# The last sixteen steps of a graph attention: who adds each step's sum to its block of nodes

## The chip, the cores and the metric

The kernel runs on one core of a Trainium2 chip. Its engines are TensorE (PE, matrix products; its weight loads are shown as PEld), VectorE (DVE), ScalarE (ACT), GpSimd (POOL) and SyncE (SP). Each takes its instructions in order; between engines, and between instructions of one engine that depend on each other, order is kept by semaphores that an instruction raises when it is done and that another waits for. SBUF is the working memory of 128 partitions, PSUM the memory into which TensorE writes. The metric is the time of one execution on the device in microseconds (us), lower is better.

## The reference, cut to what matters

One layer of graph attention over 6250 nodes and 200000 edges (sorted by receiver), followed by a mixture of eight experts:

```
q, k, v = split(layernorm(x) @ W_qkv.T + b_qkv)          # 8 heads of 32
att     = sum(q[dst] * k[src]) / sqrt(32)                # per edge and head
e       = exp(att - segment_max(att, dst)[dst])
out     = segment_sum(e / segment_sum(e, dst)[dst] * v[src], dst)
x       = x + out @ W_ff.T + b_ff
x       = x + experts(layernorm(x))                      # 2 of 8 per node
```

## The kernel before

The kernel is one program of four phases with a barrier behind each: prepare (q, k, v and the tables of edges), attention, node (normalize the sums, project, route to experts) and experts. The change lies at the end of attention, in `phase_attention`.

**Tiling.** Nodes lie in 49 blocks of 128. The edges, in tiles of 128, make 1664 visits of a tile to a block; two visits of the same block are a step, so there are 832 steps, and eight steps are a batch (104 batches). `core.acc` in SBUF holds for each block 264 columns (W): eight sums of weights and 256 sums of weighted values; before a block's turn its q rows lie there.

**A step.** POOL gathers the k and v rows of two tiles (L795, `kv_ring`). ScalarE makes one-hot matrices of the receivers and TensorE turns them and expands q to the edges (`q_edge`, three PSUM tiles). VectorE multiplies by k into the tile of products `prod` (L811, SBUF, two buffers) and reduces to scores (L820). Once in a batch the running maxima of the segments are found (`maxima` on VectorE, L826 to L867, with transposes on TensorE between its parts, and `copy_ends` on ScalarE), and ScalarE takes the exponentials (`exponentials`, L1096 to L1099; the weights go to PSUM, and also into the ring). Sixteen steps after its scores (`LAG`) a step's values are weighted in place by VectorE (`weigh`, L877: weights from PSUM, values from SBUF) and summed by block by TensorE (`sum_values`).

**The sums of steps 0 to 815.** They are accumulated in one PSUM tile, `total`. After each step ScalarE copies it to the block's place in `acc` (L1074) and multiplies it by `keep` (L1076), which is 0 where the next step is a new block and 1 otherwise. Once in a batch VectorE rescales it by `factor`, as the maximum has moved (L888, L889).

**The sums of steps 816 to 831** (the last two batches, from `TAIL` on). Scores are all done then, so `q_edge` is free: TensorE writes the sum of step r into `q_edge[r % 3]` (L969) and, from the fourth such step, waits until the step three before has been read from there (semaphore `tail_done`). ScalarE's `keep_total` copies `total` to `acc` a last time (L1066, semaphore `handed`) and then returns at once for every later step. VectorE's `add_sum` (L892 to L914) reads the block's number (`value_load`, L897), waits for the product (`mm_done`) and for the add before it, at steps 816 and 824 multiplies the block's sums by `factor` (L907, L910), and then does in one instruction `acc = acc * keep + q_edge` (L913).

**What sets the order.** The order is written out by hand. Each engine's `batch` runs over eight slots n, and the order of the calls in it is the order of that engine's work:

```
VectorE:  product, weigh, rescale, maxima, score, add_sum      # add_sum of step 8B + n - 18
TensorE:  expand_queries, turn_one_hots, maxima, sum_values    # sum_values of step 8B + n - 17
ScalarE:  one_hots_apart, copy_turned, copy_ends, one_hots, keep_total, exponentials
POOL:     the gathers alone
```

Batches 104 to 106 of this loop only drain: at 104 the weighings of 816 to 823 run with the maxima of the last batch, at its slot 7 the exponentials follow, and at 105 the weighings of 824 to 831. Exponentials (slot 7) wait for the weighing of step 823 and for the maxima's transposes; weighing 824 waits for them.

Of the kernel before, what the change touches and what calls it, by code (L numbers as in the profile page):

```python
# [23 lines left out]
ALU = mybir.AluOpType  # L24
# [6 lines left out]
P = 128  # L31
NODES = 6250
EDGES = 200000
D = 256
HEADS = 8
DH = D // HEADS
KC = D // P
BLOCKS = -(-NODES // P)
# [10 lines left out]
BATCHES = VISITS // BATCH  # L49
STEPS = BATCH // 2  # L50
DEPTH = 3
RING_STEPS = DEPTH * STEPS
LAG = 2 * STEPS
W = HEADS + D
# [662 lines left out]
def has(B, n, off):  # L717

    return B is None or 0 <= STEPS * B + n + off < STEPS * BATCHES

def phase_attention(nc, core, d):

    SPAN = HEADS * (BATCH + 1)
    with ExitStack() as st:
# [7 lines left out]
        prod = sb("a_prod", [P, 2, 2 * D], F32)  # L733
# [8 lines left out]
        factor = sb("a_factor", [P, DEPTH, HEADS], F32)  # L742

        tp = [ps(f"a_tp{i}", [P, 512], F32) for i in range(2)]
        q_edge = [ps(f"a_q_edge{i}", [P, 2 * D], F32) for i in range(3)]
# [9 lines left out]

        apart, onehot_done, tp_done, onehotT_done, q_edge_done, prod_done, att_done, pv_done, mm_done = (
            core.sem("a_" + n) for n in ("apart", "onehot", "tp", "onehotT", "q_edge", "prod", "att", "pv", "mm"))
        kept, handed, tail_done = core.sem("a_kept"), core.sem("a_handed"), core.sem("a_tail")
        TAIL = STEPS * (BATCHES - 2)
        turned, segmax_done, ends_turned, ends_done, carry_done, carried, diff_scans, diff_done, diff_turned = (  # L760
            core.sem("a_" + n) for n in ("turned", "segmax", "ends_turned", "ends", "carry", "carried", "diff_scans",
# [1 line left out]
        p_ready, p_done, own, scaled = (core.sem("a_" + n) for n in ("p_ready", "p", "own", "scaled"))  # L763
# [3 lines left out]
        with nc.Block() as block:  # L767
# [17 lines left out]
            @block.gpsimd  # L785
            def _(pool):
                def batch(at, rounds, c, B):
                    if not has(B, 0, 0):
                        return
                    need(pool, meta_in[c], 16 * (rounds + 1))  # L790
                    for n in range(STEPS):
                        slot = c * STEPS + n
                        need(pool, mm_done, at(STEPS, n - RING_STEPS + 1))
                        for u in range(2):
                            pool.indirect_dma_start(  # L795
                                kv_ring[:, 2 * slot + u, :], None, d["kv_table"],
                                bass.IndirectOffsetOnAxis(ap=meta[:, c, 2 * n + u:2 * n + u + 1], axis=0)).then_inc(row_in[slot], 16)

                for B in range(BATCHES):
                    batch(lambda k, off=0, B=B: k * B + off, B // DEPTH, B % DEPTH, B)  # L800

            @block.vector
            def _(dve):
# [85 lines left out]
                    dve.tensor_tensor(sums, f.unsqueeze(2).to_broadcast([P, HEADS, DH]), sums,  # L889
                                      ALU.mult).then_inc(scaled, 1)  # L890

                def add_sum(n, B):  # L892

                    r = STEPS * B + n - LAG - 2
                    if not TAIL <= r < STEPS * BATCHES:
                        return
                    blk = dve.value_load(core.block_of[0:1, r:r + 1], min_val=0, max_val=BLOCKS - 1)  # L897
                    own_sum = core.acc[:, bass.ds(blk * W, W)]
                    dve.wait_ge(mm_done, r + 1)
                    if r == TAIL:  # L900
                        dve.wait_ge(handed, 1)
                    else:
                        dve.wait_ge(tail_done, r - TAIL)
                    if r % STEPS == 0:
                        dve.wait_ge(p_done, r // STEPS + 1)
                        f = factor[:, r // STEPS % DEPTH, :]
                        dve.tensor_tensor(core.acc[:, bass.ds(blk * W, HEADS)], f, core.acc[:, bass.ds(blk * W, HEADS)],  # L907
                                          ALU.mult)
                        sums = core.acc[:, bass.ds(blk * W + HEADS, D)].rearrange("p (h k) -> p h k", h=HEADS)
                        dve.tensor_tensor(sums, f.unsqueeze(2).to_broadcast([P, HEADS, DH]), sums, ALU.mult  # L910
                                          ).then_inc(scaled, 1)
                        dve.wait_ge(scaled, r // STEPS + 1)
                    dve.scalar_tensor_tensor(out=own_sum, in0=own_sum, scalar=core.keep[:, r:r + 1],  # L913
                                             in1=q_edge[r % 3][:, 0:W], op0=ALU.mult, op1=ALU.add).then_inc(tail_done, 1)  # L914

                def batch(at, rounds, c, B):
                    for n in range(STEPS):
                        product(at, rounds, c, n, B)
                        weigh(at, c, n, B)
                        rescale(at, c, n, B)  # L920
                        maxima(at, rounds, c, n, B)
                        score(at, c, n, B)
                        add_sum(n, B)

                dve.memset(ends[:, :, :], -BIG).then_inc(ends_cleared, 1)
                for B in range(BATCHES + 3):
# [3 lines left out]
            def _(pe):  # L930
# [24 lines left out]
                def sum_values(at, c, n, B):  # L955

                    if not has(B, n, -LAG - 1):
                        return
                    r = n - LAG - 1
                    slot = (c * STEPS + r) % RING_STEPS  # L960
                    need(pe, pv_done, at(STEPS, r + 1))
                    need(pe, p_done, at(1, -1) if n >= 1 else at(1, -2))
                    if at(STEPS, r) >= TAIL:
                        past = at(STEPS, r) - TAIL
                        pe.wait_ge(prod_done, STEPS * BATCHES)
                        if past >= 3:
                            pe.wait_ge(tail_done, past - 2)
                        for u in range(2):
                            mm = pe.matmul(q_edge[at(STEPS, r) % 3][:, 0:W], onehot[:, slot, u, :],  # L969
                                           kv_ring[:, 2 * slot + u, D - HEADS:2 * D], start=(u == 0), stop=(u == 1))  # L970
                        mm.then_inc(mm_done, 1)
                        return
                    need(pe, kept, at(STEPS, r))
                    if r % STEPS == 0:
                        need(pe, scaled, at(1, -1))
                    for u in range(2):
                        mm = pe.matmul(total[:, 0:W], onehot[:, slot, u, :],  # L977
                                       kv_ring[:, 2 * slot + u, D - HEADS:2 * D], start=False, stop=True,
                                       skip_group_check=True)
                    mm.then_inc(mm_done, 1)  # L980
# [44 lines left out]
            def _(act):  # L1025
# [26 lines left out]
                def one_hots(at, c, n, B, ahead):  # L1052
                    if not has(B, n, ahead):
                        return
                    s = n + ahead
                    slot = (c * STEPS + s) % RING_STEPS
                    need(act, apart, at(STEPS, s + 1))
                    act.activation(onehot[:, slot, :, :], onehot[:, slot, :, :], ACT.Relu, scale=-1.0,  # L1058
                                   bias=core.ones[:, 0:1]).then_inc(onehot_done, 1)

                def keep_total(at, n, B):

                    if STEPS * B + n - LAG - 1 == TAIL - 1:
                        blk = act.value_load(core.block_of[0:1, TAIL - 1:TAIL], min_val=0, max_val=BLOCKS - 1)
                        act.wait_ge(mm_done, TAIL)
                        act.copy(core.acc[:, bass.ds(blk * W, W)], total[:, 0:W]).then_inc(handed, 1)  # L1066
                        return
                    if STEPS * B + n - LAG - 1 >= TAIL:
                        return
                    if has(B, n, -LAG - 1):  # L1070
                        blk = act.value_load(core.block_of[0:1, bass.ds(at(STEPS, n - LAG - 1), 1)], min_val=0,
                                             max_val=BLOCKS - 1)
                        need(act, mm_done, at(STEPS, n - LAG))
                        act.copy(core.acc[:, bass.ds(blk * W, W)], total[:, 0:W])  # L1074
                    if has(B, n, -LAG - 1) and has(B, n, -LAG):
                        act.activation(total[:, 0:W], total[:, 0:W], ACT.Copy,  # L1076
                                       scale=core.keep[:, bass.ds(at(STEPS, n - LAG), 1)]).then_inc(kept, 1)
# [25 lines left out]
                def batch(at, rounds, c, B):  # L1103
                    for n in range(STEPS):
                        one_hots_apart(at, rounds, c, n, B, 4)
                        copy_turned(at, c, n, B, 3)
                        copy_ends(at, n, B)
                        one_hots(at, c, n, B, 4)
                        keep_total(at, n, B)
                        exponentials(at, c, n, B)  # L1110

                start = lambda k, off=0: off
                for n in range(4):
# [638 lines left out]
```

## Time and profile before

| | us |
|---|---|
| median of 3 runs | 2944.03 (2941.22 to 2950.26) |
| the profiled execution, on the device | 2950.24 |
| its span, first to last instruction | 2948.4 |
| granted TensorE clock, mean over the span | 0.969 |

Busy shares of the span: PE 88%, PEld 67%, DVE 79%, ACT 66%, POOL 68%. The profile is of one execution. In a timeline each row gives the start, the duration, the engine, the source line, the operation, the tile written and the tiles read, the partitions x elements, and in brackets how long the engine had been idle and what released it. Rows of an engine's sequencer have a q behind the name (DVEq, ACTq): loads of a register, register arithmetic, waits. In a timeline row a duration may reach a little into the next one's start, as the engines are pipelined; a pitch is therefore read from start to start.

### The profile page before, as it was taken

How to read it: one execution, taken by the hardware profiler on the slowest of the kernel's cores; microseconds unless marked ns; L12 is line 12 of the kernel's file. 1: busy time of each engine (PE TensorE's matmuls, PEld its weight loads, DVE VectorE, ACT ScalarE, POOL GpSimd, SP SyncE). 2: the span in 40 equal slices, each digit the busy share in tenths (PEclk: the TensorE clock that was granted, in tenths of full speed). 3: DMA queues.
4: the chain of work that ended last, by engine and by line, in shares of the span. 5: the costliest groups of instructions: out<-in, count | busy, mean ns of one | idle time of the engine just before them, and what ended most of it. 6: DMA issues, size and time to landing. Idle time of an engine off the chain costs nothing. (4 is left out here: it accounts for less than half of the span.)

```text
span 2948.4 us, 52790 instructions
## 1 busy us (share of the span) xinstructions
PE 2586.4 (88%) x12050; PEld 1989.5 (67%) x12050; DVE 2325.6 (79%) x5314; ACT 1946.7 (66%) x5970; POOL 2015.8 (68%) x2023
## 2 busy tenths in 40 slices
PE   8978999998999988989899889989898762799998
PEld 5546667766666766766667667767676441688887
DVE  7858999999999999999999999999997874233333
ACT  1148888888888888888888888888887332322222
POOL 2047777777777777777777777777777156577776
PEclk9989999999999999999999999999999976899999
DMA  5567777777777777777777777777778474544342
GB/s 176 104 203 211 213 212 212 214 211 213 213 211 213 212 213 212 211 213 212 212 213 213 211 214 212 212 213 213 212 213 183 92 156 91 136 68 68 65 66 38
DMA packets 241331, 529.27 MB, mean 180 GB/s; under 512 B 63826, under 2 KB 122052, under 8 KB 240805
## 3 DMA queue, kind: packets, MB, share of 16 engines
q0 software_dynamic: 158576, 464.36, 57.2%
q1 hardware_dynamic: 75813, 54.89, 7.7%
q10 hardware_dynamic: 6672, 6.95, 0.8%
q8 instruction: 105, 1.72, 0.2%
q14 instruction: 165, 1.35, 0.2%
HBM read 485.79 MB, written 43.90 MB: 180 GB/s over the span
## 5 line engine op out<-in xcount | busy, mean ns | idle before, releaser
L795 POOL DMA_INDIRECT a_kv_ring<-kv_table,a_meta x1664 | 1600.9, 962 | 624.9 <-issue 453.6
L977 PE MATMUL a_total<-a_kv_ring,a_onehot 128*128 128x264 f32 x3264 | 912.5, 402 | 143.2 <-DVE a_total L889 141.6
L951 PE MATMUL a_q_edge<-acc,a_onehotT 128*128 x3328 | 897.5, 393 | 35.7 <-DVE a_prod L811 19.5
L951 PEld LDWEIGHTS a_q_edge<-acc,a_onehotT 128*128 128x128 f32 x3328 | 589.0, 192 | 236.5 <-issue 172.6
L977 PEld LDWEIGHTS a_total<-a_kv_ring,a_onehot 128*128 128x128 f32 x3264 | 558.8, 191 | 254.9 <-DVE a_kv_ring L877 165.1
L811 DVE TENSOR_TENSOR a_prod<-a_q_edge,a_kv_ring 128x512 f32<-128x512 f32 x832 | 568.1, 683 | 185.6 <-DVE a_att L820 105.6
L1048 ACT ACTIVATE a_onehot<-iota_bf,a_meta 128x128 f32<-128x128 bf16 x1664 | 576.1, 402 | 10.7 <-DMA a_meta<-meta_table 10.7
L877 DVE TENSOR_TENSOR a_kv_ring<-a_p,a_kv_ring 128x512 f32<-128x512 f32 x832 | 564.1, 678 | 6.2 <-ACT a_p L1096 6.2
L820 DVE TENSOR_REDUCE a_att<-a_prod 128x16 f32<-128x512 f32 x832 | 558.1, 671 | 0.4
L1074 ACT COPY acc<-a_total 128x264 f32 x815 | 309.1, 379 | 348.1 <-PE a_total L977 311.5
L1058 ACT ACTIVATE a_onehot<-a_onehot,ones 128x256 f32<-128x256 f32 x832 | 434.4, 522 | 0.1
L1076 ACT ACTIVATE a_total<-a_total,keep 128x264 f32<-128x264 f32 x815 | 377.5, 463 | 0.0
L1032 ACT COPY a_onehotT<-a_tp 128x256 f32<-128x256 f32 x832 | 309.2, 372 | 37.1 <-PE a_tp L938 33.8
L938 PE MATMUL a_tp<-ident,a_onehot 128*128 128x128 f32 x1664 | 320.8, 275 | 2.6 <-ACT a_onehot L1058 2.6
L938 PEld LDWEIGHTS a_tp<-ident,a_onehot 128*128 128x128 f32 x1664 | 236.5, 142 | 89.6 <-ACT a_onehot L1058 3.7
L1674 ACT ACTIVATE e_hT<-e_hp,b 128x256 f32<-128x256 f32 x224 | 104.8, 474 | 268.4 <-PE e_hp L1651 268.2
L1606 DVE TENSOR_SCALAR e_xnT<-e_tp,gamma,beta 128x256 f32<-128x256 f32 x112 | 55.8, 540 | 190.6 <-PE e_hp L1651 181.3
L1583 POOL DMA_INDIRECT out<-e_y,places x112 | 180.1, 1608 | 37.3 <-issue 33.2
L1651 PE MATMUL e_hp<-e_xnT,w 128*128 128x256 f32 x896 | 204.9, 382 | 0.0
L1659 PE MATMUL e_yp<-w,e_hT 128*128 128x256 f32 x896 | 202.5, 379 | 0.0
L1659 PEld LDWEIGHTS e_yp<-w,e_hT 128*128 128x128 f32 x896 | 170.2, 190 | 23.1
L1573 POOL DMA_INDIRECT e_rows<-z_table,places x114 | 120.3, 1056 | 91.3 <-PE e_tp L1636 72.2
(285 smaller groups left out, 2194.4 us busy)
## 6 DMA issues: line engine op xcount, KB each, us to landing
a_kv_ring<-kv_table,a_meta POOLq DMA_INDIRECT x1664, 3.7
kv_table<-p_kv SPq DMA_DIRECT2D x49, 256.0 KB, 2.0
w<-in_W SPq DMA_DIRECT2D x16, 512.0 KB, 4.8
a_begins<-begins_table SPq DMA_DIRECT2D x104, 64.5 KB
n_x<-in_x SPq DMA_DIRECT2D x49, 128.0 KB, 4.8
out<-acc SPq DMA_DIRECT2D x49, 128.0 KB
z_table<-n_z SPq DMA_DIRECT2D x49, 128.0 KB, 4.8
p_x_t<-in_x ACTq DMA_DIRECT2D x6, 896.0 KB, 6.7
```

Source lines behind the costliest of these rows:

```text
L795: pool.indirect_dma_start(kv_ring[:, 2 * slot + u, :], None, d["kv_table"], bass.IndirectOffsetOnAxis(ap=meta[:, c, 2 * n + u:2 * n + u + ...
L811: dve.tensor_tensor(prod[:, n % 2, :].rearrange("p (u k) -> p u k", u=2), q_edge[slot % 3][:, :].rearrange("p (u k) -> p u k", u=2), kv_ri ...
L820: dve.tensor_reduce(att[:, c, n * 2 * HEADS:(n + 1) * 2 * HEADS], prod[:, n % 2, :].rearrange("p (g k) -> p g k", k=DH), X, ALU.add).then_ ...
L877: dve.tensor_tensor(v, p.unsqueeze(3).to_broadcast([P, 2, HEADS, DH]), v, ALU.mult).then_inc(pv_done, 1)
L938: mm = pe.transpose(tp[s % 2][:, u * P:(u + 1) * P], onehot[:, (c * STEPS + s) % RING_STEPS, u, :], core.ident[:, :])
L951: mm = pe.matmul(q_edge[(c * STEPS + s) % 3][:, u * D:(u + 1) * D], onehotT[:, s % 2, u, :], core.acc[:, bass.ds(blk * W + (W + HEADS), D) ...
L977: mm = pe.matmul(total[:, 0:W], onehot[:, slot, u, :], kv_ring[:, 2 * slot + u, D - HEADS:2 * D], start=False, stop=True, skip_group_check ...
L1032: act.copy(onehotT[:, s % 2, :, :], tp[s % 2][:, 0:2 * P].rearrange("p (u e) -> p u e", u=2)).then_inc(onehotT_done, 1)
L1048: ins = act.activation(onehot[:, slot, u, :], core.iota_bf[:, :], ACT.Abs, scale=-1.0, bias=receiver[:, u:u + 1])
L1058: act.activation(onehot[:, slot, :, :], onehot[:, slot, :, :], ACT.Relu, scale=-1.0, bias=core.ones[:, 0:1]).then_inc(onehot_done, 1)
L1076: act.activation(total[:, 0:W], total[:, 0:W], ACT.Copy, scale=core.keep[:, bass.ds(at(STEPS, n - LAG), 1)]).then_inc(kept, 1)
L1659: mm = pe.matmul(yp[half][:, 0:D], hT[:, c, half * P:(half + 1) * P], core.w2[:, e, c, :], start=(c == 0), stop=(c == HC - 1))
```

## The change

The adds of the last sixteen steps go from VectorE to POOL. ScalarE now copies the sum of each step from `q_edge` into the first 264 columns of `prod[r % 2]` (semaphore `staged`), and TensorE waits for that copy, in place of the add, before it writes the tile again. The first copy also waits for the last scores (`att_done`), since `prod` held products until then; a copy from the third on waits until the add two steps before is done. On POOL, behind its last gather, `add_sum` does for each step: value load, wait for the step before, at 816 and 824 the two rescaling operations, then one operation that multiplies the block's sums by `keep` (raises `tail_done`), a wait for it and for `staged`, and one that adds the copy (raises `tail_done` again). In the draining batches ScalarE's exponentials go ahead of `keep_total`, so of the copy of step 822. VectorE's `add_sum` falls away.

```diff
--- before.py
+++ after.py
@@ -755,7 +755,7 @@
 
         apart, onehot_done, tp_done, onehotT_done, q_edge_done, prod_done, att_done, pv_done, mm_done = (
             core.sem("a_" + n) for n in ("apart", "onehot", "tp", "onehotT", "q_edge", "prod", "att", "pv", "mm"))
-        kept, handed, tail_done = core.sem("a_kept"), core.sem("a_handed"), core.sem("a_tail")
+        kept, handed, tail_done, staged = (core.sem("a_" + n) for n in ("kept", "handed", "tail", "staged"))
         TAIL = STEPS * (BATCHES - 2)
         turned, segmax_done, ends_turned, ends_done, carry_done, carried, diff_scans, diff_done, diff_turned = (
             core.sem("a_" + n) for n in ("turned", "segmax", "ends_turned", "ends", "carry", "carried", "diff_scans",
@@ -796,8 +796,33 @@
                                 kv_ring[:, 2 * slot + u, :], None, d["kv_table"],
                                 bass.IndirectOffsetOnAxis(ap=meta[:, c, 2 * n + u:2 * n + u + 1], axis=0)).then_inc(row_in[slot], 16)
 
+                def add_sum(r):
+
+                    blk = pool.value_load(core.block_of[0:1, r:r + 1], min_val=0, max_val=BLOCKS - 1)
+                    own_sum = core.acc[:, bass.ds(blk * W, W)]
+                    if r == TAIL:
+                        pool.wait_ge(handed, 1)
+                    else:
+                        pool.wait_ge(tail_done, 2 * (r - TAIL))
+                    if r % STEPS == 0:
+                        pool.wait_ge(p_done, r // STEPS + 1)
+                        f = factor[:, r // STEPS % DEPTH, :]
+                        pool.tensor_tensor(core.acc[:, bass.ds(blk * W, HEADS)], f, core.acc[:, bass.ds(blk * W, HEADS)],
+                                          ALU.mult)
+                        sums = core.acc[:, bass.ds(blk * W + HEADS, D)].rearrange("p (h k) -> p h k", h=HEADS)
+                        pool.tensor_tensor(sums, f.unsqueeze(2).to_broadcast([P, HEADS, DH]), sums, ALU.mult
+                                          ).then_inc(scaled, 1)
+                        pool.wait_ge(scaled, r // STEPS + 1)
+                    pool.tensor_tensor(own_sum, own_sum, core.keep[:, r:r + 1].to_broadcast([P, W]), ALU.mult
+                                       ).then_inc(tail_done, 1)
+                    pool.wait_ge(tail_done, 2 * (r - TAIL) + 1)
+                    pool.wait_ge(staged, r - TAIL + 1)
+                    pool.tensor_tensor(own_sum, own_sum, prod[:, r % 2, 0:W], ALU.add).then_inc(tail_done, 1)
+
                 for B in range(BATCHES):
                     batch(lambda k, off=0, B=B: k * B + off, B // DEPTH, B % DEPTH, B)
+                for r in range(TAIL, STEPS * BATCHES):
+                    add_sum(r)
 
             @block.vector
             def _(dve):
@@ -889,30 +914,6 @@
                     dve.tensor_tensor(sums, f.unsqueeze(2).to_broadcast([P, HEADS, DH]), sums,
                                       ALU.mult).then_inc(scaled, 1)
 
-                def add_sum(n, B):
-
-                    r = STEPS * B + n - LAG - 2
-                    if not TAIL <= r < STEPS * BATCHES:
-                        return
-                    blk = dve.value_load(core.block_of[0:1, r:r + 1], min_val=0, max_val=BLOCKS - 1)
-                    own_sum = core.acc[:, bass.ds(blk * W, W)]
-                    dve.wait_ge(mm_done, r + 1)
-                    if r == TAIL:
-                        dve.wait_ge(handed, 1)
-                    else:
-                        dve.wait_ge(tail_done, r - TAIL)
-                    if r % STEPS == 0:
-                        dve.wait_ge(p_done, r // STEPS + 1)
-                        f = factor[:, r // STEPS % DEPTH, :]
-                        dve.tensor_tensor(core.acc[:, bass.ds(blk * W, HEADS)], f, core.acc[:, bass.ds(blk * W, HEADS)],
-                                          ALU.mult)
-                        sums = core.acc[:, bass.ds(blk * W + HEADS, D)].rearrange("p (h k) -> p h k", h=HEADS)
-                        dve.tensor_tensor(sums, f.unsqueeze(2).to_broadcast([P, HEADS, DH]), sums, ALU.mult
-                                          ).then_inc(scaled, 1)
-                        dve.wait_ge(scaled, r // STEPS + 1)
-                    dve.scalar_tensor_tensor(out=own_sum, in0=own_sum, scalar=core.keep[:, r:r + 1],
-                                             in1=q_edge[r % 3][:, 0:W], op0=ALU.mult, op1=ALU.add).then_inc(tail_done, 1)
-
                 def batch(at, rounds, c, B):
                     for n in range(STEPS):
                         product(at, rounds, c, n, B)
@@ -920,7 +921,6 @@
                         rescale(at, c, n, B)
                         maxima(at, rounds, c, n, B)
                         score(at, c, n, B)
-                        add_sum(n, B)
 
                 dve.memset(ends[:, :, :], -BIG).then_inc(ends_cleared, 1)
                 for B in range(BATCHES + 3):
@@ -964,7 +964,7 @@
                         past = at(STEPS, r) - TAIL
                         pe.wait_ge(prod_done, STEPS * BATCHES)
                         if past >= 3:
-                            pe.wait_ge(tail_done, past - 2)
+                            pe.wait_ge(staged, past - 2)
                         for u in range(2):
                             mm = pe.matmul(q_edge[at(STEPS, r) % 3][:, 0:W], onehot[:, slot, u, :],
                                            kv_ring[:, 2 * slot + u, D - HEADS:2 * D], start=(u == 0), stop=(u == 1))
@@ -1065,7 +1065,15 @@
                         act.wait_ge(mm_done, TAIL)
                         act.copy(core.acc[:, bass.ds(blk * W, W)], total[:, 0:W]).then_inc(handed, 1)
                         return
-                    if STEPS * B + n - LAG - 1 >= TAIL:
+                    r = STEPS * B + n - LAG - 1
+                    if r >= TAIL:
+                        if r < STEPS * BATCHES:
+                            act.wait_ge(mm_done, r + 1)
+                            if r == TAIL:
+                                act.wait_ge(att_done, STEPS * BATCHES)
+                            if r - TAIL >= 2:
+                                act.wait_ge(tail_done, 2 * (r - TAIL - 1))
+                            act.copy(prod[:, r % 2, 0:W], q_edge[r % 3][:, 0:W]).then_inc(staged, 1)
                         return
                     if has(B, n, -LAG - 1):
                         blk = act.value_load(core.block_of[0:1, bass.ds(at(STEPS, n - LAG - 1), 1)], min_val=0,
@@ -1106,8 +1114,11 @@
                         copy_turned(at, c, n, B, 3)
                         copy_ends(at, n, B)
                         one_hots(at, c, n, B, 4)
+                        if B >= BATCHES:
+                            exponentials(at, c, n, B)
                         keep_total(at, n, B)
-                        exponentials(at, c, n, B)
+                        if B < BATCHES:
+                            exponentials(at, c, n, B)
 
                 start = lambda k, off=0: off
                 for n in range(4):
```

## Rows read from the trace of the kernel before

**Rows 1.** The page, part 2: busy tenths in 40 slices of 73.7 us, two engines.

```profile
DVE  7858999999999999999999999999997874233333
...
POOL 2047777777777777777777777777777156577776
```

**Rows 2.** Timeline, all engines: start us, us, engine, line, operation [idle before].

```profile
2304.99 0.38 ACT L1066 COPY acc<-a_total 128x264 f32 x1 [2.49 <-PE a_total L977]
...
2306.61 0.17 DVE L907 TENSOR_TENSOR acc<-a_factor,acc 128x8 f32 x1 [1.56 <-PE a_q_edge L969]
...
2306.74 0.42 DVE L910 TENSOR_TENSOR acc<-a_factor,acc 128x256 f32 x1
```

**Rows 3.** Timeline of VectorE: the steady tail and its end.

```profile
2320.17 0.68 DVE L877 TENSOR_TENSOR a_kv_ring<-a_p,a_kv_ring 128x512 f32<-128x512 f32 x1
2320.77 0.48 DVE L913 SCALAR_TENSOR_TENSOR acc<-acc,keep,a_q_edge 128x264 f32 x1
2321.17 0.68 DVE L877 TENSOR_TENSOR a_kv_ring<-a_p,a_kv_ring 128x512 f32<-128x512 f32 x1
...
2324.82 0.48 DVE L913 SCALAR_TENSOR_TENSOR acc<-acc,keep,a_q_edge 128x264 f32 x1
2325.52 0.49 DVE L913 SCALAR_TENSOR_TENSOR acc<-acc,keep,a_q_edge 128x264 f32 x1 [0.21 <-DVE acc L913]
2326.35 0.49 DVE L913 SCALAR_TENSOR_TENSOR acc<-acc,keep,a_q_edge 128x264 f32 x1 [0.34 <-PE a_q_edge L969]
```

**Rows 4.** Timeline of POOL from its last gather on.

```profile
2283.01 0.96 POOL L795 DMA_INDIRECT a_kv_ring<-kv_table,a_meta  x1 [0.30 <-issue]
2327.14 0.13 POOL L1256 IOTA g_rank_i<- 128x8 int32 x1 [43.17 <-POOLq L767]
```

**Rows 5.** Timeline, all engines: around the last batch's exponentials.

```profile
2315.34 0.68 DVE L877 TENSOR_TENSOR a_kv_ring<-a_p,a_kv_ring 128x512 f32<-128x512 f32 x1
...
2316.12 0.26 ACT L1096 ACTIVATE a_p<-a_turn 128x128 f32<-128x128 f32 x1 [8.99 <-DVE a_kv_ring L877]
...
2316.41 0.69 DVE L877 TENSOR_TENSOR a_kv_ring<-a_p,a_kv_ring 128x512 f32<-128x512 f32 x1
```

**Rows 6.** Lines of POOL: memsets, count | busy us, mean ns | idle before.

```profile
L225 POOL MEMSET acc<- 128x264 f32 x1 | 0.3, 334 | 0.0
...
L1744 POOL MEMSET const-float32-0.0<- 128x1 f32 x1 | 0.1, 99 | 0.2 <-issue 0.2
```

**Rows 7.** Timeline of VectorE: two scans, the second waiting for the first.

```profile
2303.59 0.41 DVE L826 TENSOR_TENSOR_SCAN a_fwd<-a_begins,a_turn 128x128 f32<-128x128 f32 x1
2304.04 0.42 DVE L828 TENSOR_TENSOR_SCAN a_segmax<-a_begins,a_fwd 128x128 f32<-128x128 f32 x1
```

**Rows 8.** Waits of POOL: us in total, times, longest.

```profile
POOL e_rows L1573 <- POOL e_rows L1563: 0.3, 1, 0.3
```

**Rows 9.** The source line of VectorE's value load: ns min/median/max, on its sequencer.

```profile
L897 DVEq TENSOR_LOAD <-block_of x16: 296/302/556, 2304.1 to 2325.5; - x16
L897 DVEq FUSED_REGOPS  x16: 190/190/216, 2304.6 to 2325.9; - x16
```

**Rows 10.** Lines of VectorE in the tail, 2304 to 2327.1 us: operations with two SBUF inputs.

```profile
L828 DVE TENSOR_TENSOR_SCAN a_segmax<-a_begins,a_fwd 128x128 f32<-128x128 f32 x2 | 0.8, 425 | 0.1
...
L854 DVE TENSOR_TENSOR a_carry<-a_chain,a_rows 1x128 f32<-1x128 f32 x2 | 0.6, 346 | 0.0
L826 DVE TENSOR_TENSOR_SCAN a_fwd<-a_begins,a_segmax 128x128 f32<-128x128 f32 x1 | 0.4, 425 | 0.0
L845 DVE TENSOR_TENSOR_SCAN a_chain<-a_rows,a_ends 1x136 f32<-1x136 f32 x1 | 0.4, 419 | 0.0
...
L846 DVE TENSOR_TENSOR_SCAN a_chain<-a_rows,a_ends 1x136 f32<-1x136 f32 x1 | 0.4, 403 | 0.0
...
L850 DVE TENSOR_TENSOR a_drop<-a_ends,a_chain 1x8 f32<-1x8 f32 x1 | 0.2, 158 | 0.0
```

**Rows 11.** Windows: stretch, us, busy us (x) PE PEld DVE ACT POOL, PEclk, DMA share, GB/s.

```profile
2337.00:2347.00 10.00, 4.99 (x24) 3.63 (x24) 8.05 (x38) 5.76 (x13) 0.00 (x0) 1.00 0.38 118
2347.00:2357.00 10.00, 7.02 (x22) 4.23 (x20) 7.04 (x33) 4.00 (x12) 6.90 (x8) 0.66 0.65 121
```

## The prediction

> **What bounds the kernel now.** I first read the slices of the span: from about 2200 us on VectorE gives way to other stages, and POOL, busy at seven tenths through attention, drops to one tenth in the slice around 2300 us [rows 1]. So I went to the timeline of all engines there. The last sixteen steps (816 to 831) run from ScalarE's hand-over copy, which ends at 2304.99 + 0.38 = 2305.37 us, to the last add, which ends at 2326.35 + 0.49 = 2326.84 us [rows 2, 3]. What is seen between them is VectorE without gaps: a weighing, then an add, then the next weighing, 0.60 + 0.40 = 1.00 us a step [rows 3]. VectorE sets this end, and the barrier behind it starts the node stage; TensorE and ScalarE follow it. POOL issued its last gather at 2283.01 us and stands idle for 43.17 us until the node stage [rows 4]. A microsecond at this end is therefore a microsecond of the kernel, in either direction, and the change can touch only this stretch of 21 us.
>
> **What is removed.** VectorE loses sixteen adds and two rescalings. Up to the end of weighing 823, at 2315.34 + 0.68 = 2316.02 us [rows 5], that is five adds of 0.40 and one rescaling of 0.6 [rows 2, 3]: it would end at 2313.4. What still orders VectorE there is the maxima in between and the exponentials of the last batch, which start 0.1 us behind it, with weighing 824 another 0.3 us later [rows 5]: 2313.8, and eight weighings on VectorE is done at 2313.8 + 8 x 0.60 = 2318.6 us. The last product takes 1.5 us (the add at 2324.82 starts where weighing 831 ends, the one that needs its product at 2326.35 [rows 3]); with a copy of 0.38 and an add of 0.33 at least, the stage would end near 2320.8. That is the floor, 6.0 us under 2326.84, whatever POOL costs. It is not what comes: the adds become a chain on POOL.
>
> **What ScalarE adds.** Sixteen copies of 128x264 from the PSUM sums into the product tile, 0.38 us each by the hand-over copy of that size [rows 2], 6.1 us in all, in an engine that stands idle for 9.0 us ahead of the exponentials alone [rows 5]. I cost them at nothing: TensorE now waits for copy r-3 in place of add r-3, and copy r needs add r-2, so a copy is finished a whole POOL step before its add. If POOL were fast this cover would go, and one copy would stand in the last step (it is in the floor above). Queued behind these waits on ScalarE are the ends' copies and the exponentials. With the exponentials put ahead of the copy of step 822, they wait for copy 821, and so for add 819: about 2313.5 + 0.4 = 2313.9 us by the POOL times below, still ahead of 2316.12 [rows 5]. Weighing 831 then ends near 2319, long before POOL's last add.
>
> **What POOL adds.** No gather is moved: they are all issued before, as the idle row shows [rows 4], and no queue is passed. Each step now costs two 128x264 operations on POOL (multiply by keep, then add), each waiting for the one before through a semaphore. The trace of before has no two-input operation on POOL, so its duration is bounded. A memset of the same 264 columns takes 0.334 us, one of a single column 0.099 [rows 6]: one pass over 264 columns is 0.235 us. Low end: 0.334, everything in one pass. High end: two operands read and one written one after the other, 0.099 + 3 x 0.235 = 0.80 us. If the write goes beside the reads it is two passes, 0.57. I take the middle of two and three passes, **0.68 us**, the rows being of the same engine and width.
>
> The Trainium skill (GPSIMD Engine Reference, section "Performance versus the Vector engine") speaks against such a move: it has a two-input add take about twice VectorE's time, 4497 ns for 2048 columns. By that, as an estimate, 264 columns are 0.58 us, and the sum below would come to +5.6 us in place of +9.0.
>
> The gap from one operation's end to the start of the one that waits for it: 0.03 us between VectorE's two scans with fixed addresses (2303.59 + 0.41 to 2304.04) [rows 7]; 0.3 us from POOL's own memset to the gather that waits for it [rows 8]. VectorE's add behind add, with the same register arithmetic for the block's address, shows 0.21 us (2324.82 + 0.49 to 2325.52, the idle time of that row) [rows 3]. I take **0.21**, the nearest in kind. The value load of the next block number (0.302 + 0.190 us on VectorE [rows 9]) I cost at nothing: it runs in the sequencer while the 0.68 us add executes. If that cover fails it costs 0.49 us a step (a rival below).
>
> The rescaling at 816 and 824: the 8-column operation puts the 256-column one back by 0.13 us, as on VectorE (2306.61 to 2306.74) [rows 2], and that takes 0.66 by the same price, plus the gap: 1.00 us each.
>
> **The sum.** POOL starts at 2305.37 + 0.21 = 2305.58. Rescaling to 2306.58; multiply 816 to 2307.26 while copy 816 ends at 2307.0, so the first add waits for nothing. Step: 2 x (0.68 + 0.21) = 1.78 us, against 1.00 now. Eight steps, rescaling, eight steps, without the last gap: 2306.58 + 14.24 + 1.00 + 14.24 - 0.21 = 2335.85 us. Against 2326.84 that is **+9.0 us**. At the low ends (0.334 and 0.03) POOL would be done by 2318 and the floor holds: -6.0. At the high ends (0.80 and 0.30): a step of 2.20, 2305.67 + 2.42 + 35.2 - 0.30 = 2342.99, +16.2. The profiled execution took 2950.24 us, 1.8 us more than its span and the highest of the runs shown; its median is 2944.03. The difference is inside one stage, so I add it to the median: 2944.0 + 9.0 = **2953.0 us**.
>
> A measurement of this kernel can hardly tell less than 0.3% (8.8 us) from no change, and the forecast stands on that line.
>
> **The rivals.** *VectorE stays the bound.* The place is POOL's operation pitch; the point of decision is 34 such pitches plus 2 x 0.13 filling the 21.26 us from 2305.58 to 2326.84, that is 0.62 us for operation and gap together, against my 0.89. Below it the kernel is not slower, down to the floor: 2938.0 us. For it: the memset of this width takes 0.334. Against it: two operands to fetch, and a dependent gap each. Chance 0.13.
>
> *VectorE and POOL hold each other up.* In this stretch VectorE has seven operations that take both inputs from SBUF after POOL starts: L845, L846, L850, two of L854, L826 on segmax and the second L828: 0.42 + 0.40 + 0.16 + 0.69 + 0.43 + 0.43 = 2.53 us [rows 10]. If POOL stands still for all of them, the chain ends 2.5 us later: 2955.5 us. The rows of before can't show it, since POOL does nothing there. The Trainium skill (SBUF — State Buffer, section "Who interferes with whom") has exactly this pair, a VectorE operation with two SBUF inputs and a POOL operation that reads SBUF, exclude one another. The weighings are outside it, their weights lying in PSUM. Chance 0.15.
>
> *The value load is not hidden,* POOL's sequencer issuing it only once the add is done: 16 x 0.49 = 7.8 us more, 2960.8 us. For it: nothing on POOL shows such a load. Against it: VectorE's loads run beside its operations [rows 3, 9], a step there keeping to 1.00 us. Chance 0.09.
>
> *TensorE's clock falls sooner,* with its products spread over 30 us in place of 21. The granted clock is 1.00 (2.4 GHz) at 2337 to 2347 us and 0.66 in the next 10 us, a mix with 1.2 GHz, and VectorE's busy time falls from 8.05 to 7.04 us with it [rows 11]. If that drop came 20 us earlier, some 2.5 us would be added: 2955.5. Chance 0.06.
>
> *The change does not do what it says,* POOL still being busy with gathers: excluded by the 43 us of idle time [rows 4]; 0.02, with no time of its own.
>
> **How the numbers follow.** The forecast has the remaining 0.55. Its own spread (op and gap between 0.75 and 1.03 a pitch) lies on both sides of 8.8 us: 0.27 same, 0.28 slower. VectorE as bound is at most 6.0 us faster: 0.10 same, and 0.03 faster where floor and measurement both fall low. The mutual hold-up is 0.03 same, 0.12 slower; value load and clock are slower, 0.15; the last is same, 0.02. Together faster 0.03, same 0.42, slower 0.55. The range leaves out the floor of the first rival and the high ends taken together with a hold-up: 2943.5 to 2961.5.
>
> **What would show it.** Right: POOL's two operations of a step at 0.6 to 0.75 us each and a step pitch of 1.6 to 1.9; POOL's last add ending near 2336 with the node stage's first row 0.3 to 0.5 us behind it; VectorE's last weighing 10 us or more ahead of that; ScalarE's copies waiting for POOL; exponentials near 2314. Wrong: a POOL pitch under 0.62 us, a chain of waits in the tail that runs through VectorE's weighings, a pitch that changes while VectorE scans, or a node stage that grows.

## The result, and the profile after

The changed kernel takes 2964.18 us in the median (2959.64 to 2969.65, five runs), the kernel before 2947.36 (2941.22 to 2950.26, five runs); the ratio is 1.0066, 95% interval 1.0054 to 1.0079. That is 17 us slower by the medians and about 19 by the ratio, where 9 were forecast, and the time lies above the range. The profiled execution took 2969.65 us, its span is 2967.9 us.

Each profile can be cut at four places: the end of ScalarE's hand-over copy, the end of the last add, the node stage's first row on VectorE, and the first memset of the expert stage on POOL. All in us; the kernels of the experiments, which the next section describes, stand here too.

| kernel | hand-over to last add | last add to node stage | node stage | expert stage |
|---|---|---|---|---|
| before | 21.47 | 0.32 | 186.97 | 434.27 |
| before, second profile (f4) | 21.65 | 0.32 | 189.30 | 434.85 |
| changed | 29.22 | 8.53 | 194.01 | 433.96 |
| e1 no drain; again (f3) | 27.78; 29.17 | 0.47; 0.47 | 199.27; 199.11 | 433.38; 433.20 |
| e2 late memset | 21.35 | 7.97 | 194.17 | 433.71 |
| e3 late wait | 21.64 | 8.00 | 187.17 | 434.58 |
| e4 TensorE busy | 27.84 | 8.53 | 189.85 | 433.92 |
| e5 no drain, TensorE partly busy | 28.31 | 0.47 | 191.63 | 434.92 |
| e6 exponentials last | 29.69 | 8.53 | 194.12 | 434.36 |
| e7 spare adds | 23.58 | 0.32 | 191.64 | 434.35 |
| e8 spare memsets | 21.44 | 0.32 | 186.63 | 435.04 |
| e9 no drain, TensorE busy; f1; f2 | 28.39; 28.42; 28.46 | 0.88; 0.84; 0.83 | 188.73; 188.77; 189.12 | 433.12; 434.92; 434.58 |
| e10 POOL first five | 19.96 | 0.33 | 191.98 | 434.42 |
| e11 no drains in before | 21.09 | 0.40 | 189.40 | 431.68 |

The hand-over itself ended between 2299.0 and 2306.2 us in these profiles, in either kind of kernel. In the first pair of profiles the 19.5 us between the spans are -3.2 ahead of the hand-over, +7.8 in the chain, +8.2 between the last add and the node stage, +7.0 in the node stage and -0.3 behind it.

POOL's timeline of the changed kernel, from the hand-over to the node stage, answers to [rows 2, 3, 4]:

```profile
2302.38 0.20 POOL L810 TENSOR_TENSOR acc<-a_factor,acc 128x8 f32 x1 [22.49 <-ACT acc L1066]
2302.54 0.61 POOL L813 TENSOR_TENSOR acc<-a_factor,acc 128x256 f32 x1
2303.23 0.63 POOL L816 TENSOR_TENSOR acc<-acc,keep 128x264 f32 x1
2304.00 0.74 POOL L820 TENSOR_TENSOR acc<-acc,a_prod 128x264 f32 x1
...
2308.20 0.63 POOL L816 TENSOR_TENSOR acc<-acc,keep 128x264 f32 x1 [0.18 <-POOL acc L820]
2310.26 0.75 POOL L820 TENSOR_TENSOR acc<-acc,a_prod 128x264 f32 x1 [1.44 <-ACT a_prod L1076]
...
2329.95 0.63 POOL L816 TENSOR_TENSOR acc<-acc,keep 128x264 f32 x1 [0.18 <-POOL acc L820]
2330.66 0.74 POOL L820 TENSOR_TENSOR acc<-acc,a_prod 128x264 f32 x1
2339.91 0.14 POOL L1267 IOTA g_rank_i<- 128x8 int32 x1 [8.51 <-POOLq L767]
```

The multiply takes 0.63 us, the add 0.74, the gaps are 0.08 and 0.18: a step is 0.63 + 0.08 + 0.74 + 0.18 = 1.63 us. Then no operation runs for 8.5 us. L767 is the line at which the attention block opens and to which its barrier is booked. The view of that source line shows what lies there (engine's sequencer, operation, ns min/median/max, start):

```profile
L767 DVEq DRAIN  x1: 4898/4898/4898, 2312.6 to 2312.6; - x1
L767 PEldq DRAIN  x1: 1157/1157/1157, 2323.9 to 2323.9; - x1
L767 ACTq DRAIN  x1: 391/391/391, 2328.3 to 2328.3; - x1
L767 POOLq DRAIN  x1: 9022/9022/9022, 2330.6 to 2330.6; - x1
```

```profile
L767 POOLq DRAIN  x1: 26312/26312/26312, 2278.3 to 2278.3; - x1
...
L767 DVEq DRAIN  x1: 498/498/498, 2326.4 to 2326.4; - x1
```

There POOL's drain ran from 2278.3 to 2304.6 us, 22 us ahead of VectorE. [Rows 4] show that time as idle; it was idle for operations only.

### The profile page after: what moved, and what is told of

The parts are those of the page before. It is cut to its first block and busy times, and to the rows that moved or that the text cites. A ratio compares the mean times of both kernels' runs of the same rounds, so it can differ in the third digit from the quotient of the medians.

```text
span 2967.9 us, 52839 instructions
## 1 busy us (share of the span) xinstructions
PE 2597.8 (88%) x12050; PEld 1998.2 (67%) x12050; DVE 2321.1 (78%) x5294; ACT 1951.7 (66%) x5986; POOL 2036.6 (69%) x2059
```

## The experiments

**e1: the changed kernel, block closed without POOL's drain.**

```diff
-        with nc.Block() as block:
+        with nc.Block(no_gpsimd_drain=True) as block:
...
+                pool.wait_ge(tail_done, 2 * (STEPS * BATCHES - TAIL))
```

> The changed kernel with the attention block closed without POOL's drain; POOL instead waits for its last add. Theory (the drain): the 8.5 us between POOL's last add (ends 2331.40) and the node stage's first row (2339.93) are POOL's DRAIN, so the gap falls to under 1 us and the time by about 8 us, and by some 3 us more if TensorE's shorter idle time leaves the node stage faster: 2952 to 2956 us, ratio 1.002 to 1.004. Rival (the adds leave work behind that the barrier has to wait for in any case): the gap stays near 8 us and the ratio near 1.0066.

The option in the first line leaves POOL's DRAIN out; the last line has POOL wait for its last add instead. The gap fell from 8.53 to 0.47 us:

```profile
2327.34 0.74 POOL L820 TENSOR_TENSOR acc<-acc,a_prod 128x264 f32 x1
2328.53 0.13 POOL L1268 IOTA g_rank_i<- 128x8 int32 x1 [0.45 <-POOLq L767]
```

That is the drain. But the time came to 2962.96 us, ratio 1.0050 (1.0028 to 1.0072), above the 1.002 to 1.004 expected: in the profile the node stage took 199.3 us. The interval overlaps that of the changed kernel, so the rows show the drain here, and the timed runs alone do not.

**e2 and e3: the kernel before, with a memset of one column on POOL behind the last product, and with that wait alone.**

```diff
+                pool.wait_ge(mm_done, STEPS * BATCHES)
+                pool.memset(late[:, :], 0.0)        # e2 only
```

> The kernel before, with one memset of a single column into a tile of its own on POOL, behind a wait for the last product (step 831); VectorE adds as before. Theory (the drain): the node stage starts about 8.3 us behind this memset, so about 7.5 us later than before, with a chain on VectorE that is unchanged; the time rises by 8 to 12 us. Rival (the cost belongs to the thirty-six operations of the adds): nothing moves, ratio within 0.001 of 1.

> The kernel before, with a wait for the last product on POOL and no operation behind it. Tells from where the drain counts. If its time runs from the moment at which POOL's sequencer reaches it, the cost is as with the late memset, 8 to 12 us. If it runs from POOL's last operation, which here is the last gather 40 us earlier, the cost is 0. I lean to the first.

Ratios 1.0039 (1.0026 to 1.0051) and 1.0043 (1.0028 to 1.0058), with VectorE's chain as before. In e3, at VectorE's last add, which ends at 2320.65 us:

```profile
L767 POOLq DRAIN  x1: 8218/8218/8218, 2320.2 to 2320.2; - x1
L767 DVEq DRAIN  x1: 498/498/498, 2320.2 to 2320.2; - x1
```

```profile
2328.65 0.18 DVE L1291 TENSOR_SCALAR n_sums<-acc 128x32 f32<-128x32 f32 x1 [8.00 <-PEq L767]
```

So 8.2 us are paid without any add on POOL, and even without an operation: what counts is when POOL's sequencer comes to the drain. The rival that the adds leave work behind is out. Why the drain lasts 8.2 us with POOL long idle, no run shows.

**e4, e5, e9: TensorE kept busy** with transposes of the identity into a free PSUM tile: 64 behind the last product of the changed kernel (e4), 28 there in e1's kernel (e5), and in e1's kernel 4 ahead of each waiting product and 56 behind the last (e9; f1 and f2 are further executions of it).

```diff
+                pe.wait_ge(onehotT_done, STEPS * BATCHES)
+                for _ in range(64):
+                    pe.transpose(tp[0][:, 0:P], core.ident[:, :], core.ident[:, :])
```

> The changed kernel with 64 transposes of the identity into a free PSUM tile behind TensorE's last product, some 12 us of work in its 15 us of idle time. Theory (the clock): the node stage took 194 us after and 187 us before because the granted clock was 0.50 in the 10 us ahead of it; with TensorE at work it starts at 1.00 and the stage comes back by 3 to 7 us, ratio near 1.005. Rival (the node stage's length has another cause, or varies by itself): no change against the changed kernel, ratio 1.0066.

> The changed kernel without POOL's drain, and with 28 transposes (about 5.3 us) behind TensorE's last product. Theory (drain and clock are both paid): without the drain the stage behind still took 199 us against 187 before, at a granted clock of 0.50 in most of its first half, and that swallowed the saved 8 us; with TensorE at work up to the barrier the node stage takes 187 to 192 us and the time is 2953 to 2957 us, ratio about 1.002 to 1.003, what the longer chain alone costs (6 to 8 us). Rival (the length of the node stage does not follow from TensorE's idle time ahead of it): node stage still at 194 to 199 us, ratio about 1.005.

> The changed kernel without POOL's drain, and with TensorE at work all through the tail: four transposes ahead of each product that waits for a copy, 56 (some 6.4 us) behind the last one, so that it is busy up to the barrier. Theory (chain, drain and clock, each paid by itself): the node stage starts and goes on at a granted clock near that of before and takes 187 to 190 us, and what is left is the longer chain, 28 us against 21.5: +6 to +9 us, ratio 1.002 to 1.003. Rival (the node stage is 192 us or more whenever the tail runs on POOL, whatever TensorE does): ratio 1.0045 or more.

Ratios 1.0054 (1.0037 to 1.0071), 1.0044 (1.0027 to 1.0061) and 1.0048 (1.0031 to 1.0064); e4 came near the 1.005 expected, e5 and e9 lie above their 1.002 to 1.003. The transposes took 0.11 us each, not 0.19, so that in e4 and e5 they filled only half of the idle time; only e9 is the clean case. Its windows (10 us ahead of the node stage, then 80 us; columns as in [rows 11]), first e9, then e1:

```profile
2319.00:2329.00 10.00, 10.00 (x80) 9.24 (x78) 0.00 (x0) 1.76 (x5) 8.20 (x12) 1.00 0.01 2
2329.00:2409.00 80.00, 52.88 (x176) 33.53 (x176) 59.99 (x260) 29.98 (x77) 34.70 (x41) 0.77 0.53 126
```

```profile
2318.00:2328.00 10.00, 3.96 (x11) 2.49 (x10) 0.00 (x0) 1.89 (x5) 8.46 (x13) 0.67 0.01 2
2328.00:2408.00 80.00, 58.48 (x153) 36.65 (x154) 55.66 (x244) 26.57 (x69) 27.83 (x35) 0.56 0.45 109
```

With TensorE at work throughout, the granted clock is 1.00 (2.4 GHz) up to the barrier and 0.77 in the next 80 us, and VectorE gets 260 instructions done there; with TensorE busy for 4 of the 10 us it is 0.67, then 0.56, and 244. The node stage takes 189 us in three profiles of e9's kernel and 199 us in both of e1's: between these two kernels, which differ in the transposes and a wait ahead of them, 10 us hang on what TensorE did ahead of the stage. It is no rule for the others. In e3 TensorE is idle for 8.7 us ahead of the stage, as in e2, and yet the clock stays high:

```profile
2318.60:2328.60 10.00, 1.34 (x6) 0.68 (x4) 1.50 (x4) 0.00 (x0) 0.00 (x0) 0.67 0.00 0
2328.60:2408.60 80.00, 50.93 (x176) 33.20 (x176) 60.19 (x262) 29.95 (x77) 33.83 (x41) 0.78 0.52 126
```

Its node stage takes 187 us, that of e2 194 at 0.65. In f4 and e7, with TensorE at work up to the barrier, the clock in the 80 us is 0.70 and 0.68 and the stage takes 189 and 192 us. The stage is long where the clock in it is low; what decides the clock, these runs settle for e1 and e9 only. Nor did the time come down: e9's ratio of 1.0048 is not below e1's 1.0050.

> The kernel of e9_pe_always_busy once more, to see where its executions differ: the profiled one took 2953.07 us with a node stage of 188.7 us, three others 2958.6 to 2965.3. Theory (the clock in the node stage): the chain is 28.4 us again, and what the execution takes above 2953 us is in the node stage. Rival: the difference lies ahead of the hand-over (prepare and the main loop), which ended at 2299 to 2305 us in the profiles so far.

> As f1_pe_always_busy_again, the same kernel a third time: what it takes above 2953 us is in the node stage (theory) or ahead of the hand-over (rival).

> The kernel of e1_no_drain once more. Theory (the clock): with TensorE idle ahead of the barrier the node stage is 192 us or longer again (199.3 in the first profile). Rival (199.3 us was a matter of that execution): 187 to 190 us.

> The kernel before once more. Theory (the clock): with TensorE at work up to the barrier the node stage is 187 us again, as in the profile of before and that of e8_spare_memsets. Rival: it is 191 us or more in some executions of before as well, and the 7 us between the first two profiles are partly spread.

f1 took 2960.91 and f2 2959.20 us, against 2953.07 in the first profile, with the same chain and node stage; their hand-over ended at 2306.15 and 2304.41 us against 2300.18. Here the rival holds in the main: most of what differs between executions of this kernel lies ahead of the hand-over. The kernel before in f4 (2952.97 us) has a node stage of 189.3 us, between what theory and rival expected. f3 shows e1's long node stage again, 199.1 us.

**e6: ScalarE's exponentials back behind the copy of step 822.**

```diff
-                        if B >= BATCHES:
-                            exponentials(at, c, n, B)
                         keep_total(at, n, B)
-                        if B < BATCHES:
-                            exponentials(at, c, n, B)
+                        exponentials(at, c, n, B)
```

> The changed kernel with ScalarE's exponentials back behind the copy of step 822, as the order was before. Theory (POOL's chain sets the end): the exponentials start one POOL step later, 1.6 us, and weighing 824 with them, but POOL does not come to step 824 before that, so the chain from the hand-over to the last add stays at 27.8 to 29.2 us and the ratio at 1.0066. Rival (the order of ScalarE is on the path): chain longer by about 1.6 us, ratio 1.0071.

Ratio 1.0062 (1.0045 to 1.0079), chain 29.69 us. That is 0.5 us over the changed kernel, but this half microsecond lies at steps 816 to 820, ahead of the exponentials: their order decides nothing as long as POOL's chain is the longer.

**e7 and e8: who holds up whom.** The kernel before, with eight adds of 128x264, or sixteen memsets of 528 columns, on spare tiles on POOL from the hand-over on.

```diff
+                pool.wait_ge(handed, 1)
+                for i in range(8):
+                    pool.tensor_tensor(spare[:, 2, :], spare[:, 0, :], spare[:, 1, :], ALU.add).then_inc(spared, 1)
+                    pool.wait_ge(spared, i + 2)
```

> The kernel before, with eight adds of 128x264 on tiles of their own on POOL from the hand-over on; nothing waits for them and POOL's drain is over before VectorE's chain ends. Theory (POOL and VectorE hold each other up where both read two inputs from SBUF): VectorE's scans and carries (L845 to L854, L826, second L828), 0.16 to 0.43 us before, take up to twice as long, the weighings (one input from PSUM) stay at 0.68; the chain from the hand-over is 1 to 2 us longer, the time within a few us of before. Rival (they were slowed by their own dependences on ScalarE and TensorE in the changed order): durations as before.

> The same with sixteen memsets of 528 columns in place of the adds, POOL writing SBUF and reading nothing. If POOL's reads are what holds VectorE up, its scans and carries stay at 0.16 to 0.43 us; if any use of SBUF by POOL does, they are lengthened as with the adds.

VectorE's lines in the tail (count | busy us, mean ns), to be laid beside [rows 10]; first with POOL's adds, then with its memsets, last in the changed kernel:

```profile
L885 DVE TENSOR_TENSOR a_kv_ring<-a_p,a_kv_ring 128x512 f32<-128x512 f32 x14 | 9.5, 680 | 0.0
...
L862 DVE TENSOR_TENSOR a_carry<-a_chain,a_rows 1x128 f32<-1x128 f32 x2 | 1.1, 566 | 0.0
L854 DVE TENSOR_TENSOR_SCAN a_chain<-a_rows,a_ends 1x136 f32<-1x136 f32 x1 | 0.9, 900 | 0.0
L867 DVE TENSOR_SCALAR a_drop<-a_drop 1x8 f32<-1x8 f32 x1 | 0.7, 707 | 0.0
```

```profile
L860 DVE TENSOR_TENSOR a_carry<-a_chain,a_rows 1x128 f32<-1x128 f32 x2 | 0.6, 345 | 0.0
L864 DVE COPY a_ends<-a_chain 1x8 f32<-1x8 f32 x1 | 0.5, 543 | 0.0
L865 DVE TENSOR_SCALAR a_drop<-a_drop 1x8 f32<-1x8 f32 x1 | 0.5, 478 | 0.0
...
L852 DVE TENSOR_TENSOR_SCAN a_chain<-a_rows,a_ends 1x136 f32<-1x136 f32 x1 | 0.4, 404 | 0.0
```

```profile
L871 DVE TENSOR_TENSOR_SCAN a_chain<-a_rows,a_ends 1x136 f32<-1x136 f32 x1 | 0.9, 875 | 0.0
```

Beside POOL's adds the second scan takes 900 ns against 403 before and the two carries 566 in the mean against 346, and the chain is 23.58 us; beside its memsets both are as before, and only a copy and a one-input operation of 8 columns are longer (543 and 478 ns against 152 and 153). The weighings stay at 680. In the changed kernel the same scan takes 875 ns. POOL pays a little too: of the eight adds in e7 one took 0.88 us, the others 0.74 to 0.78. Each of the two runs is a single execution.

**e10: POOL takes steps 816 to 820, VectorE the rest.**

```diff
-                for r in range(TAIL, STEPS * BATCHES):
+                for r in range(TAIL, TAIL + 5):
                     add_sum(r)
...
+                        add_sum(n, B)               # VectorE, from step TAIL + 5 on, as before
```

> POOL and ScalarE take steps 816 to 820 alone, VectorE adds 821 to 831 as before; the block is closed with POOL's drain. Theory (the harm is in POOL being last): POOL is done about 11 us behind the hand-over, its 8.3 us of drain are over before VectorE's chain, which ends 20 to 22 us behind the hand-over; the node stage follows within 0.5 us and takes 187 us; ratio 0.999 to 1.001. Rival (adds on POOL cost by themselves, wherever they stand): five sixteenths of the loss, 1.002.

Ratio 0.9999 (0.9990 to 1.0009). POOL's last add ends at 2311.61 us, its drain by 2319.9, and VectorE's chain, 1.5 us shorter than before, at 2322.37:

```profile
L767 POOLq DRAIN  x1: 9022/9022/9022, 2310.8 to 2310.8; - x1
```

Adds on POOL cost nothing where POOL is not the last to arrive.

**e11: the kernel before, all four blocks closed without POOL's drain.** The edit is e1's first, at each of the four blocks.

> The kernel before with all four blocks closed without POOL's drain. Theory (a drain costs only where POOL is the last to arrive): nothing at the end of prepare and of attention, where it was over 100 and 22 us ahead of the others; 2 us at the end of the node stage, where POOL's drain ended 2.0 us behind VectorE's last work; 3 us at the end of the kernel, whose last 3.15 us are POOL's drain. Together 5 us less: ratio 0.998 to 0.999. Rival (the barrier without drain only moves the same work): ratio 1.000.

Ratio 0.9979 (0.9970 to 0.9987), 2941.20 us: the fastest of all, and faster than both kernels. The expert stage is 2.6 us shorter than before or more, and at the end of the node stage VectorE's last row ends 0.4 us ahead of the expert stage's first, 2.3 before. The node stage itself took 189.4 us, no less than before, so its part of the gain is not seen in this profile.

## Why the prediction was wrong

**What it had right.** POOL's chain sets the end, VectorE's last weighing is over long before (2317.4 against 2331.4 us), and ScalarE's copies and its new order cost nothing (e6). The chain was forecast at 30.5 us and measured at 29.2. Its terms: operation 0.68 against 0.63 and 0.74; gap 0.21 against 0.08 and 0.18; step 1.78 against 1.63; rescaling 1.00 against 0.85. In part the agreement is luck: by these terms the chain is 27.8 us, as e1 and e4 show it, and 1.4 us of the 29.2 are a wait at step 819 that the sum did not have. The estimate from the Trainium skill (GPSIMD Engine Reference, section "Performance versus the Vector engine"), 0.58 us an operation, was under both measured ones.

**The step that failed** is in its first part: "A microsecond at this end is therefore a microsecond of the kernel", and with it, as a sign of being right, "the node stage's first row 0.3 to 0.5 us behind it", behind POOL's last add. The wait at the barrier was put at what it is behind VectorE's add. The prediction took the 43 us of [rows 4] for free time of POOL. They held the drain, which no row of operations shows; moving the last add to POOL put 8.2 us of it behind the add, onto the path (e1, e2, e3). The section on rivals asked what is late next for VectorE and for TensorE's clock, and did not ask it for the barrier. The trace of before had the price, one stage on, where POOL's last gather ends at 2505.7 us and its drain ends 2.0 us behind VectorE's last row:

```profile
L1221 POOLq DRAIN  x1: 9322/9322/9322, 2504.5 to 2504.5; - x1
```

```profile
2514.13 0.53 POOL L1563 MEMSET e_rows<- 128x512 f32 x1 [8.45 <-POOLq L1221]
```

With 8.2 us more the sum would have been +17, near the measured 17 to 19. That nearness is no proof of the whole: the first pair of profiles has 7.8 + 8.2 us in chain and barrier, and 7.0 more in the node stage.

**The clock** was a rival at 2.5 us and 0.06. It did fall sooner, but TensorE's idle time of 14.9 us ahead of the node stage, drain included, goes with it, and not products spread thinner: the granted clock was 0.50 in the 10 us ahead of the stage, and the stage took 194 us after in place of 187 to 189, in e1 199. The size was too small. It is no fixed price: e2 and e3 leave TensorE idle for the same 8.7 us and show 194 and 187, and e10, with TensorE at work, 192. So the share of the clock in the first pair's 7.0 us is argued from e9 against e1, and not shown.

**The mutual hold-up** was forecast as 2.5 us on POOL's chain. It fell on VectorE for the most part: its operations from the first scan of `a_chain` to the last on `a_drop` took 3.6 us (2304.35 to 2307.97) against 1.65 before, while POOL's adds stayed within 0.02 us of one another. It came back to POOL as the one wait of 1.44 us at step 819 in the timeline above, since TensorE's product of that step stands behind the transposes of the carries. The wait is in f3 too (1.43 us), and in e1 and e4 there is none. The Trainium skill (SBUF — State Buffer, section "Who interferes with whom") says that a VectorE operation with two SBUF inputs collides with a POOL operation that reads SBUF and not with one that only writes; e7 and e8 agree, 900 against 404 ns.

**What stays open.** From the hand-over on, e9's kernel takes 5 to 10 us more than before by the profiles (651.1 to 653.0 us to the end of the span, against 643.0 and 646.1), but 12 to 14 by the timed runs. The profiles put the spread ahead of the hand-over; why the timed runs of e9 lay higher in it was not settled.

## What to carry to other kernels

Before an engine that was done early is given the last work of a stage, look at what its sequencer does between that work and the barrier: the rows of the barrier's source line show it, and another stage of the same trace, where that engine does come last, shows its price. An engine can be idle in every row of operations and still not be free. Work for POOL belongs where its drain ends ahead of the others (e10). Or the block is closed without the drain, with a wait on POOL's last operation in its place; that took the gap at the barrier to 0.47 us (e1), and it paid in time where POOL had no chain of its own (e11).

## What the runs showed of the hardware

- POOL's drain at a barrier took 8.2 us from the moment its sequencer reached it, though POOL's last operation lay more than 40 us back (e3), and ended 8.2 us behind the last add of the changed kernel. It is no constant: 3.15 us at the end of the program, 26.3 us at the end of attention in the kernel before, where gathers were still under way, and at the end of the node stage 9.3 us, but 10.5 us in e1 and e9, where the drain ahead of it had been left out. So 1.2 of the 8 us that e1 saves at the first barrier come back in its node stage.
- On POOL a multiply of 128x264 with one operand a repeated column took 0.63 us, and an add of two full operands 0.74. No run separates the operation from the operand.
- The node stage took 189 us with TensorE busy ahead of it and 199 with it idle for the last 6.6 to 6.9 us, in every profile of these two kernels (e9, f1, f2 against e1, f3). Across kernels it does not hold: 187 us in e3, where TensorE was idle for 8.7 us, and 192 in e7 and e10, where it was at work.
